# DLRM tower on eight cores: near factors and x1 in PSUM, three banks for ScalarE, the MLP's dense part inside the last fold

## The chip, the cores and the metric

The kernel runs on the eight cores of one Trainium2 chip. Each core works on 64 of the 512 batch rows and the cores exchange nothing, so the time of a run is that of its slowest core. The metric is device microseconds of the slowest core, the median of several runs.

## The reference, cut to what matters

39 embedding tables are looked up, and two layers of a compressed interaction network (CIN) and a three-layer MLP follow. D is 16, and M is 39.

```python
e = jnp.stack([tbl_f[ids[:, f]] for f in range(39)], axis=1)      # [512, 39, 16], = x0

def _cin_layer(x0, xk, W, b):
    out = jnp.einsum('bhd,bmd,shm->bsd', xk, x0, W) + b[None, :, None]
    return jax.nn.relu(out)
x1 = _cin_layer(x0, x0, W1, b1)        # W1 [128, 39, 39]
x2 = _cin_layer(x0, x1, W2, b2)        # W2 [128, 128, 39]
z = concat([x1.sum(-1), x2.sum(-1)])
h = concat([z, dense_ctx])             # 256 + 16
h = relu(h @ W_top1 + b_top1); h = relu(h @ W_top2 + b_top2); y = h @ W_top3
```

## The kernel before, in words

A core's 64 rows times D = 16 give 1024 columns, which are eight tiles of 128. The tiles stand in five units of 1, 1, 2, 2 and 2 tiles (`UNIT_TILES`), numbered 0 to 4; the tiles are numbered 0 to 7. The x0 of a unit is prepared as a whole, and layer 2 runs tile by tile.

**Rows of the tables.** GpSimd issues indirect gathers (L327 for units 0 and 1, L334 for the rest). The x0 of units 0 and 1 is laid out on chip: VectorE masks the gathered rows (L743), TensorE spreads them with selection matrices (L390, L399), and ScalarE copies the near factors to SBUF (L639). Units 2 to 4 go through a DRAM scratch: SyncE stores the gathered rows (L271) and reads them back as `near` (L287) and as seven `far` slices (L291). Each unit from 3 on needs five gathers. Two are issued ahead, and `GATHERS_BEHIND` (L96) puts the other eight behind GpSimd's additions of certain tiles: an entry (tile, j) puts them behind addition j of that tile.

**Layer 1** of a unit is seven products near x far on VectorE (`multiply_pairs`, L682), seven matmuls that add them up in the bank `x1_ps` (`layer1`, L437), and two ReLUs on ScalarE (L598 gives `x1_hi` in a rounded format, L599 gives `x1` in SBUF). VectorE then makes `x1_lo` = x1 - x1_hi (L687) and sums x1 over d (L690).

**Layer 2** of a tile has ten groups g0 to g9 of four (the last: three) fields. A group is three matmuls of 512 columns into one bank: hi x hi (L472), hi x lo (L473) and, once `x1_lo` is there, lo x hi (L477). `KINDS` says who takes a group from its bank: "V" groups go to VectorE, which multiplies by x0 and adds up (L706, L709), "A" groups go to ScalarE (L612, four multiplications a group), whose products GpSimd adds (L351, five additions in a full tile). V groups rotate over three banks `yv`, A groups over four banks `ya`, and one of these is also taken for each fold. The fold of a tile (`sum_x2`) transposes GpSimd's and VectorE's sums into one bank (L493, L500, L506); it is issued behind group 6 of the next tile (group 8 in tile 1), and ScalarE's ReLU (L620) and VectorE's sum over d (L714) follow. All eight PSUM banks are taken.

**What sets the order.** Each engine runs its own list in program order, with semaphores between the engines. Within a unit the slot number `at` counts groups from the unit's start, and the tables `T_AT`, `X0_AT`, `PAIRS_AT`, `L1_AT`, `RELU_AT`, `LO_AT` and `P1_AT` say behind or ahead of which slot the next unit's transposes, x0 copies, pair products, layer-1 matmuls, ReLUs, differences and sums are issued.

**Start and end.** Before its first data TensorE runs matmuls on a constant tile (L384): ten, seven more once the first gathers are issued, and one behind the first layout. The MLP comes last: eight records each of dense (L517), p1 (L519) and p2 matmuls (L522), then L530, L535 and L537. A matmul of 4-byte data has two records in the profile, so "x2" is one matmul.

Of the kernel before, what the change touches and what calls it, by code (L numbers as in the profile page):

```python
# [6 lines left out]
P = 128  # L7
# [14 lines left out]
def build_tower(nc, dense_t, ids_base, table, routes, spread, w1_both, b_cin, w2_t, w_top1, b_top1,  # L22
# [52 lines left out]
    V_RING, A_RING = 3, 4  # L75
# [7 lines left out]
    T_AT = [None, 4, 4, 4]  # L83
    X0_AT = [0, 4, 5, 5]
    PAIRS_AT = [[0] * FAR_HEAD + [1] * (KT - FAR_HEAD), [5, 5, 6, 8, 8, 8, 8]] + [[5, 6, 7, 8, 9, 10, 11]] * 2
    L1_AT = [[6, 6, 6, 6, 7, 7, 7], [7, 7, 8, 9, 9, 9, 9]] + [[9, 10, 11, 12, 13, 14, 15]] * 2
    RELU_AT = [7, 9, 16, 16]
    LO_AT = [7, 9, 17, 17]
    P1_AT = 5
# [6 lines left out]
    GATHERS_BEHIND = {(0, 0): 2, (0, 1): 1, (2, 0): 1, (2, 1): 1, (2, 2): 1, (3, 0): 1, (3, 1): 1}  # L96
    assert GATHERS_AHEAD + sum(GATHERS_BEHIND.values()) == sum(n for _, _, n in SHAPES[ON_CHIP + 1:])

    WARM_UPS, WARM_COLS = (10, 7, 1), 256
# [4 lines left out]
    assert C1 == A_RING and C2 < V_RING and S == P  # L104
# [19 lines left out]
    with ctx:  # L124
# [37 lines left out]
        x1 = sb("x1", [S, NS])  # L162
# [21 lines left out]
        x1_ps = pb("x1_ps", [P, GM * S])  # L184
        x0_ps = x1_ps[:, 0:UN_MOST // P * FIELDS]
# [3 lines left out]
        far_ps = [[ya[t // FAR_PER_BANK][0:KR, t % FAR_PER_BANK * P:(t % FAR_PER_BANK + 1) * P] for t in range(KT)],  # L189
                  [(yv[V_RING - 1] if t < FAR_HEAD else x1_ps)[0:KR, t % FAR_HEAD * P:(t % FAR_HEAD + 1) * P]  # L190
                   for t in range(KT)]]
        h1_ps = [bank[:, 0:BATCH] for bank in ya]
        h2_ps = [bank[:, 0:BATCH] for bank in yv[0:C2]]
        y_ps = yv[C2][0:1, 0:BATCH]
# [186 lines left out]
        def _(pe):  # L381
# [25 lines left out]
            def lay_out_first():  # L407
                lay_out_near(0)
                warm_up(WARM_UPS[2])
# [4 lines left out]
            def lay_out_second(part):  # L414

                if part == 0:
                    pe.wait_ge(near_set, 2)
                    pe.wait_ge(x1_done, 1)
# [6 lines left out]
            def transpose_x0(u):  # L425
                pe.wait_ge(near_in[u], 16 * KS)
                pe.wait_ge(x1_done, u)
# [52 lines left out]
            def sum_x2(tile):  # L480
# [62 lines left out]
            warm_up(WARM_UPS[1])  # L543
            pe.wait_ge(routes_in, 16)
# [41 lines left out]
        def _(act):  # L586
# [7 lines left out]
            def relu_x1(u):  # L594
# [4 lines left out]
                nc.scalar.activation(x1[:, unit_cols(u)], out, ACT.Relu, bias=b1c).then_inc(x1_done, 1)  # L599
# [40 lines left out]

            copy_near(0)
# [233 lines left out]
```

## Time and profile before

| what | value |
|---|---|
| median of 3 runs | 117.98 us (117.47 to 119.76) |
| profiled execution, its own time | 117.74 us |
| span of its slowest core (core 5) | 115.9 us |
| spans of the eight cores | 107.3 to 115.9 us |
| busy on core 5 (span 115.9 us) | PE 106.8, DVE 69.9, ACT 66.3, POOL 70.3 us |

The span runs from the first to the last instruction of a core in the profiled execution; 1.84 us of the time lie around it. PE is TensorE (PEld: its weight loads), DVE is VectorE, ACT is ScalarE, POOL is GpSimd and SP is SyncE. PEclk is TensorE's granted clock in tenths of 2.4 GHz, so that 9 or more is 2.4 GHz and 5 is 1.2 GHz.

### The profile page before, as it was taken

Reading aid. Unit: us, or ns where it says so; the run is one execution under the profiler, and the core shown is the slowest. Engines: PE = TensorE matmul, PEld = TensorE weight load, DVE = VectorE, ACT = ScalarE, POOL = GpSimd, SP = SyncE. Lnnn points to the kernel's source line nnn. Section 1 sums busy time; section 2 is a strip of 40 time slices with the busy share of each in tenths; the row PEclk is TensorE's granted clock in tenths of the full one; section 3 lists DMA queues with packets and bytes.
Section 4 is the critical chain, followed back from the end, with each engine's and each line's share of the span. In section 5 each row is a group of like instructions: output and inputs, shape, how many; then the busy total and the mean of one; then the engine's idle time right before and its main releaser. Section 6 shows DMA issues by size and latency. Waiting matters only on the chain.

```text
span 115.9 us, 1691 instructions; the slowest of 8 cores (107.3 to 115.9 us)
## 1 busy us (share of the span) xinstructions
PE 106.8 (92%) x493; PEld 86.1 (74%) x493; DVE 69.9 (60%) x195; ACT 66.3 (57%) x222; POOL 70.3 (61%) x65
## 2 busy tenths in 40 slices
PE   5995899999999999689999999199999999999993
PEld 4883698876788787367886687079888878877891
DVE  0005384229954899939899867316692876866310
ACT  4000442467077996059873889444838888788321
POOL 1788041770988898404999999904736669848000
PEclk9999955555599999999999999967999999999999
DMA  3699994132552145000001000479800000000000
GB/s 27 141 201 236 259 287 168 17 22 35 156 157 20 28 128 188 7 6 0 3 3 15 8 6 6 68 211 216 223 3 3 0 3 0 0 0 0 6 0 0
DMA packets 9794, 8.27 MB, mean 71 GB/s; under 512 B 4745, under 2 KB 8713, under 8 KB 9785
## 3 DMA queue, kind: packets, MB, share of 16 engines
q1 hardware_dynamic: 9145, 8.00, 28.4%
q0 software_dynamic: 640, 0.17, 2.1%
q8 instruction: 4, 0.07, 0.2%
q14 instruction: 5, 0.04, 0.1%
HBM read 7.97 MB, written 0.20 MB: 70 GB/s over the span
## 4 chain that ended last, share of the span: by engine, by line
PE 58%; DMA 13%; POOL 11%; DVE 8%; issue 3%; ACT 3%; SPq 1%; POOLq 0%
POOL psum_g L351 8%; PE x_ps L437 8%; DMA routes_sb<-routes 7%; PE ya L472 7%; PE ya L473 6%; PE ya L477 6%; DVE far L682 5%; PE yv L472 5%; PE yv L477 5%; PE yv L473 5%; POOL rows L334 3%; DMA near<-x_scratch 3%; PE yv L390 3%; DMA rows<-table,ids_sb 2%; PE ya L399 2%
## 5 line engine op out<-in xcount | busy, mean ns | idle before, releaser
L612 ACT ACTIVATE prod<-ya,x 128x128 f32<-128x128 f32 x187 | 52.1, 382 | 15.7 <-PE ya L477 13.5
L351 POOL TENSOR_TENSOR psum_g<-psum_g,prod 128x512 f32<-128x512 f32 x29 | 37.6, 1298 | 10.1 <-ACT prod L612 7.8
L709 DVE SCALAR_TENSOR_TENSOR acc<-yv,x,acc 128x128 f32<-128x128 f32 x109 | 31.0, 342 | 9.4 <-PE yv L477 9.4
L472 PE MATMUL ya<-w_hi,x_hi 128*128 128x512 f32 (+1 forms) x47 | 22.3, 474 | 0.6 <-ACT x_hi L598 0.6
L682 DVE TENSOR_TENSOR far<-near,far 120x256 f32<-120x256 f32 x21 | 18.0, 891 | 5.9 <-DMA far<-x_scratch 5.9
L334 POOL DMA_INDIRECT rows<-table,ids_sb x15 | 15.3, 1018 | 6.9 <-PE x_ps L437 4.0
L473 PE MATMUL ya<-w_lo,x_hi 128*128 128x512 f32 (+1 forms) x47 | 19.4, 414 | 0.0
L477 PE MATMUL ya<-w_hi,x_lo 128*128 128x512 f32 (+1 forms) x47 | 19.4, 412 | 0.0
L437 PE MATMUL x_ps<-far,w1s 120*128 120x256 f32 (+1 forms) x70 | 17.9, 376 | 1.0 <-DVE far L682 1.0
L351 POOL TENSOR_TENSOR psum_g<-prod 128x512 f32<-128x512 f32 x8 | 10.7, 1332 | 13.2 <-ACT prod L612 13.1
L437 PEld LDWEIGHTS x_ps<-far,w1s 120*128 120x128 f32 x70 | 12.4, 217 | 4.5 <-DVE far L682 3.1
L472 PE MATMUL yv<-w_hi,x_hi 128*128 128x512 f32 (+1 forms) x33 | 14.9, 451 | 0.0
L473 PE MATMUL yv<-w_lo,x_hi 128*128 128x512 f32 (+1 forms) x33 | 13.3, 404 | 0.0
L477 PE MATMUL yv<-w_hi,x_lo 128*128 128x512 f32 (+1 forms) x33 | 13.3, 404 | 0.0
L472 PEld LDWEIGHTS ya<-w_hi,x_hi 128*128 128x128 f32 x47 | 9.5, 202 | 2.6 <-ACT x_hi L598 1.0
L477 PEld LDWEIGHTS ya<-w_hi,x_lo 128*128 128x128 f32 x47 | 9.4, 200 | 2.2
L384 PE MATMUL x_ps<-warm 128*128 128x256 f32 x36 | 9.9, 436 | 1.2 <-DVE warm L733 1.2
L473 PEld LDWEIGHTS ya<-w_lo,x_hi 128*128 128x128 f32 x47 | 9.3, 198 | 1.3
L384 PEld LDWEIGHTS x_ps<-warm 128*128 128x128 f32 x36 | 7.8, 222 | 2.6 <-DVE warm L733 1.2
L472 PEld LDWEIGHTS yv<-w_hi,x_hi 128*128 128x128 f32 x33 | 6.6, 200 | 1.6 <-issue 0.2
L473 PEld LDWEIGHTS yv<-w_lo,x_hi 128*128 128x128 f32 x33 | 6.7, 202 | 1.4
L477 PEld LDWEIGHTS yv<-w_hi,x_lo 128*128 128x128 f32 x33 | 6.6, 201 | 1.3
(71 smaller groups left out, 95.2 us busy)
## 6 DMA issues: line engine op xcount, KB each, us to landing
w<-w_t SPq DMA_DIRECT2D x4, 512.0 KB, 7.7
far<-x_scratch SPq DMA_DIRECT2D x9, 160.0 KB
far<-x_scratch SPq DMA_DIRECT2D x9, 120.0 KB
wt<-w_top SPq DMA_DIRECT2D x2, 512.0 KB, 6.1
w<-w_both SPq DMA_DIRECT2D x1, 840.0 KB, 8.4
w<-w_t SPq DMA_DIRECT2D x1, 448.0 KB, 9.4
near<-x_scratch SPq DMA_DIRECT2D x9, 40.0 KB
rows<-table,ids_sb POOLq DMA_INDIRECT x15, 2.6
```

The costliest lines, as they stand in the source:

```text
L334: nc.gpsimd.indirect_dma_start(out=rows[u][:, j * D:(j + 1) * D], out_offset=None, in_=table, in_offset=bass.IndirectOffsetOnAxis(ap=ids_s ...
L351: nc.gpsimd.tensor_tensor(out, before, pr[:, j + 1, :], ALU.add).then_inc(added, 1)
L384: nc.tensor.matmul(out, warm[:, 0:P], warm[:, 0:out.shape[1]], start=True, stop=True)
L390: last = nc.tensor.matmul(near_ps[u], picks[lo:hi, j].rearrange("p k m -> p (k m)"), masked[lo:hi, j].rearrange("p b d -> p (b d)"), start ...
L399: last = nc.tensor.matmul(far_ps[u][t], spread_sb[:, t, :], x0m, start=True, stop=True)
L437: last = nc.tensor.matmul(x1_ps[:, 0:UNIT_TILES[u] * P], w1s[:, t, :], far[u][:, t, :], start=(t == 0), stop=(t == KT - 1))
L472: nc.tensor.matmul(out, hi, w2_hi[:, cols], start=True, stop=False)
L473: nc.tensor.matmul(out, hi, w2_lo[:, cols], start=False, stop=False)
L477: nc.tensor.matmul(out, x1_lo[:, tile * P:(tile + 1) * P], w2_hi[:, cols], start=False, stop=True).then_inc(yv_full if KINDS[tile][g] == " ...
L612: last = nc.scalar.activation(prod[:, tile % PROD_BUFS, k, j * S:(j + 1) * S], bank[:, j * S:(j + 1) * S], ACT.Copy, scale=x0_scalar(tile, ...
L682: nc.vector.tensor_tensor(far[u][:, t, :], near[u][:], factors, ALU.mult).then_inc(pairs_done, 1)
L709: nc.vector.scalar_tensor_tensor(out=half, in0=y, scalar=x, in1=half, op0=ALU.mult, op1=ALU.add).then_inc(macs, 1)
```

## The change

The near factors of units 2 to 4 are copied by ScalarE into a PSUM bank (`set_near`), and the pair products read them there. The second ReLU writes x1 back into its own bank, and the difference and the sum over d read it there; the sum now follows the difference directly. The bank for this is taken from the `ya` ring, which has three banks instead of four. Transposes, pair products and layer-1 matmuls of unit 2 are issued one slot earlier in some places. Two gathers of unit 4 move from tile 3 to tile 1, and its other three stay with tile 2. The constant matmuls at the start are 10 + 5, then 2 and 1 behind the landing of the first two gathers, and 1 as before. The dense part of the MLP's first layer is issued within the last fold, into four banks that are free by then.

```diff
-    V_RING, A_RING = 3, 4
+    V_RING, A_RING = 3, 3
-    T_AT = [None, 4, 4, 4]
+    T_AT = [None, 3, 4, 4]
-    PAIRS_AT = [[0] * FAR_HEAD + [1] * (KT - FAR_HEAD), [5, 5, 6, 8, 8, 8, 8]] + [[5, 6, 7, 8, 9, 10, 11]] * 2
-    L1_AT = [[6, 6, 6, 6, 7, 7, 7], [7, 7, 8, 9, 9, 9, 9]] + [[9, 10, 11, 12, 13, 14, 15]] * 2
+    PAIRS_AT = [[0] * FAR_HEAD + [1] * (KT - FAR_HEAD), [4, 4, 5, 7, 7, 7, 7]] + [[5, 6, 7, 8, 9, 10, 11]] * 2
+    L1_AT = [[6, 6, 6, 6, 7, 7, 7], [6, 6, 7, 8, 8, 9, 9]] + [[9, 10, 11, 12, 13, 14, 15]] * 2
-    P1_AT = 5
+    NEAR_AT = [None, 3, 3, 3]
-    GATHERS_BEHIND = {(0, 0): 2, (0, 1): 1, (2, 0): 1, (2, 1): 1, (2, 2): 1, (3, 0): 1, (3, 1): 1}
+    GATHERS_BEHIND = {(0, 0): 2, (0, 1): 1, (1, 0): 1, (1, 1): 1, (2, 0): 1, (2, 1): 1, (2, 2): 1}
-    WARM_UPS, WARM_COLS = (10, 7, 1), 256
+    WARM_UPS, WARM_COLS = (10, 5, 2, 1, 1), 256
...
-        x1 = sb("x1", [S, NS])
...
+        near_bank = pb("near_bank", [P, GM * S])
...
-        h1_ps = [bank[:, 0:BATCH] for bank in ya]
-        h2_ps = [bank[:, 0:BATCH] for bank in yv[0:C2]]
-        y_ps = yv[C2][0:1, 0:BATCH]
+        v_last = [yv[(v_before[LAST] + k) % V_RING] for k in range(NV[LAST])]
+        a_last = [ya[at_a["products", LAST, g] % A_RING] for g, _ in A_GROUPS[LAST]]
+        H1_V = 1, 2
+        h1_ps = [bank[:, 0:BATCH] for bank in
+                 (near_bank, v_last[H1_V[0]], v_last[H1_V[1]], ya[at_a["x2", LAST - 1, 0] % A_RING])]
+        h2_ps = [bank[:, 0:BATCH] for bank in a_last[-2:]]
+        y_ps = v_last[-1][0:1, 0:BATCH]
...
             def transpose_x0(u):
                 pe.wait_ge(near_in[u], 16 * KS)
-                pe.wait_ge(x1_done, u)
+                pe.wait_ge(lo_done, u)
+                pe.wait_ge(p1_done, u)
...
                 for q in range(GM):
                     nc.tensor.matmul(out, psum_g[:, tile % 2, q * S:(q + 1) * S], eye_sb[:],
                                      is_transpose=True, start=(len(left) == 0 and q == 0), stop=False)
+                if tile == LAST:
+                    mlp_dense()
                 for k in left[-1:]:
                     add_product(k)
...
+            def mlp_dense():
+                pe.wait_ge(mlp_in, 16 * 7)
+                pe.wait_ge(pairs_done, UNITS * KT)
+                pe.wait_ge(macs, ops_through[v_before[LAST] + H1_V[1]])
+                pe.wait_ge(x2_set, LAST)
+                for c in range(C1):
+                    nc.tensor.matmul(h1_ps[c], wt1_dense[:, c * P:(c + 1) * P], dense[:], start=True, stop=False)
             def mlp():
                 sum_x2(LAST)
-                pe.wait_ge(mlp_in, 16 * 7)
                 pe.wait_ge(p1_done, UNITS)
-                pe.wait_ge(x2_set, LAST)
-                pe.wait_ge(prod_done, a_before[TILES])
-                for c in range(C1):
-                    nc.tensor.matmul(h1_ps[c], wt1_dense[:, c * P:(c + 1) * P], dense[:], start=True, stop=False)
...
             warm_up(WARM_UPS[1])
+            for j in range(2):
+                pe.wait_ge(rows_first_in[j], 16)
+                warm_up(WARM_UPS[2 + j])
...
-                nc.scalar.activation(x1[:, unit_cols(u)], out, ACT.Relu, bias=b1c).then_inc(x1_done, 1)
+                nc.scalar.activation(out, out, ACT.Relu, bias=b1c).then_inc(x1_done, 1)
...
+            def set_near(u):
+                act.wait_ge(near_in[u], 16 * KS)
+                act.wait_ge(pairs_done, (u if u > ON_CHIP else 1) * KT)
+                nc.scalar.copy(near_bank[0:KR, 0:UNIT_TILES[u] * P], near[u][:]).then_inc(near_set, 1)
...
+                    if u + 1 < UNITS and at == NEAR_AT[u]:
+                        set_near(u + 1)
...
-                factors = far[u][:, t, :] if u >= ON_CHIP else far_ps[u][t]
-                nc.vector.tensor_tensor(far[u][:, t, :], near[u][:], factors, ALU.mult).then_inc(pairs_done, 1)
+                if u < ON_CHIP:
+                    near_of, far_of = near[u][:], far_ps[u][t]
+                else:
+                    near_of, far_of = near_bank[0:KR, 0:UNIT_TILES[u] * P], far[u][:, t, :]
+                nc.vector.tensor_tensor(far[u][:, t, :], near_of, far_of, ALU.mult).then_inc(pairs_done, 1)
...
-                nc.vector.tensor_tensor(x1_lo[:, cols], x1[:, cols], x1_hi[:, cols], ALU.subtract).then_inc(lo_done, 1)
+                nc.vector.tensor_tensor(x1_lo[:, cols], x1_ps[:, 0:UNIT_TILES[u] * P], x1_hi[:, cols],
+                                        ALU.subtract).then_inc(lo_done, 1)
```

The second `lay_out_second` wait, the bank of the seventh far slice of unit 0 (now `near_bank`) and the call of `sum_x1` behind each `split_lo` change in the same way.

## Rows read from the trace of the kernel before

**Rows 1.** The cores view: span and mean granted clock.

```profile
core 0: 109.3 us, clock 0.969
```

**Rows 2.** The page's slices on core 5: granted TensorE clock, 2.9 us a slice.

```profile
PEclk9999955555599999999999999967999999999999
```

**Rows 3.** Timeline of TensorE, core 5: start us, duration us, instruction [idle before].

```profile
1.20 9.17 PE L384 MATMUL x_ps<-warm 128*128 128x256 f32 x34 [1.20 <-DVE warm L733]
12.03 1.07 PE L390 MATMUL yv<-masked,picks 128*120 128x128 f32 x6 [1.66 <-DVE masked L743]
...
20.95 0.78 PE L472 MATMUL ya<-w_hi,x_hi 128*128 128x512 f32 x1
...
36.61 0.39 PE L472 MATMUL ya<-w_hi,x_hi 128*128 128x512 f32 x1
```

**Rows 4.** The same on core 0.

```profile
11.00 1.07 PE L390 MATMUL yv<-masked,picks 128*120 128x128 f32 x6 [0.21 <-issue]
...
17.01 0.48 PE L472 MATMUL ya<-w_hi,x_hi 128*128 128x512 f32 x1
...
27.82 0.39 PE L472 MATMUL ya<-w_hi,x_hi 128*128 128x512 f32 x1
```

**Rows 5.** The first gathers on core 5: microseconds from issue to landing, least/median/most.

```profile
DMA to landing us min/median/max: 5.9/6.9/8.0
```

**Rows 6.** Timeline of TensorE, core 5, layer 1 of unit 2.

```profile
45.82 0.60 PE L437 MATMUL x_ps<-far,w1s 120*128 120x256 f32 x2
...
48.08 1.13 PE L437 MATMUL x_ps<-far,w1s 120*128 120x256 f32 x4 [0.71 <-DVE far L682]
```

**Rows 7.** Timeline of VectorE, core 5, the same stretch.

```profile
42.26 1.11 DVE L709 SCALAR_TENSOR_TENSOR acc<-yv,x,acc 128x128 f32<-128x128 f32 x4
43.30 5.06 DVE L682 TENSOR_TENSOR far<-near,far 120x256 f32<-120x256 f32 x5
```

**Rows 8.** Timeline of GpSimd, core 5, the same stretch.

```profile
41.91 5.83 POOL L351 TENSOR_TENSOR psum_g<-psum_g,prod 128x512 f32<-128x512 f32 x4 [0.19 <-ACT prod L612]
```

**Rows 9.** The tile far on core 5: durations ns least/median/most.

```profile
L682 DVE TENSOR_TENSOR far<-near,far x21: 408/730/1987, 40.9 to 85.9; 120x256 f32<-120x256 f32 x21
...
L682 DVE TENSOR_TENSOR far<-near,yv x4: 280/281/290, 26.1 to 26.7; 120x128 f32<-120x128 f32 x4
```

**Rows 10.** Timeline of TensorE, core 5, first tile of unit 3.

```profile
75.51 0.31 PE L429 MATMUL x_ps<-routes_sb,near 40*128 40x40 f32 x2 [2.70 <-DMA near<-x_scratch]
...
79.38 0.53 PE L472 MATMUL ya<-w_hi,x_hi 128*128 128x512 f32 x1
```

**Rows 11.** The same on core 0.

```profile
69.40 0.31 PE L429 MATMUL x_ps<-routes_sb,near 40*128 40x40 f32 x2 [1.03 <-DMA near<-x_scratch]
...
71.71 0.47 PE L472 MATMUL ya<-w_hi,x_hi 128*128 128x512 f32 x1
```

**Rows 12.** Timeline of GpSimd, core 5, the last gather of unit 4.

```profile
67.59 0.96 POOL L334 DMA_INDIRECT rows<-table,ids_sb  x1 [0.16 <-POOL psum_g L351]
```

**Rows 13.** Waits on core 0: waiting line, releaser: us in total, times, longest.

```profile
PE x_ps L437 <- DVE far L682: 2.6, 4, 0.7
```

**Rows 14.** Timeline of GpSimd, core 0, additions of tile 1.

```profile
36.30 5.51 POOL L351 TENSOR_TENSOR psum_g<-psum_g,prod 128x512 f32<-128x512 f32 x4
```

**Rows 15.** Timeline of TensorE, core 0, tile 1 and the start of unit 2.

```profile
29.64 0.50 PE L477 MATMUL ya<-w_hi,x_lo 128*128 128x512 f32 x1 [0.73 <-DVE x_lo L687]
...
43.41 0.79 PE L472 MATMUL ya<-w_hi,x_hi 128*128 128x512 f32 x1 [0.56 <-ACT x_hi L598]
...
49.91 0.32 PE L429 MATMUL x_ps<-routes_sb,near 40*128 40x40 f32 x2
```

**Rows 16.** Waits on core 5 in the last fold.

```profile
PEld x_ps L493 <- ACT prod L612: 0.3, 1, 0.3
```

**Rows 17.** The chain that ended last, core 5: start us, length us, what.

```profile
108.76 1.03 PE ya L517 x8
```

**Rows 18.** Timeline of VectorE, core 5, the last sum over d.

```profile
109.20 0.29 DVE L714 TENSOR_REDUCE p_t<-x 128x8 f32<-128x128 f32 x1 [1.35 <-ACT x L620]
```

More of the change, by code:

```diff
@@ L103, in build_tower @@
     DENSE = dense_t.shape[0]
-    assert C1 == A_RING and C2 < V_RING and S == P
+    assert C1 == A_RING + 1 and C2 < V_RING and S == P
     ring_a = []
@@ L188, in build_tower @@
         FAR_PER_BANK = 2
-        far_ps = [[ya[t // FAR_PER_BANK][0:KR, t % FAR_PER_BANK * P:(t % FAR_PER_BANK + 1) * P] for t in range(KT)],
+        far_ps = [[(ya + [near_bank])[t // FAR_PER_BANK][0:KR, t % FAR_PER_BANK * P:(t % FAR_PER_BANK + 1) * P] for t in range(KT)],
                   [(yv[V_RING - 1] if t < FAR_HEAD else x1_ps)[0:KR, t % FAR_HEAD * P:(t % FAR_HEAD + 1) * P]
                    for t in range(KT)]]
-        h1_ps = [bank[:, 0:BATCH] for bank in ya]
-        h2_ps = [bank[:, 0:BATCH] for bank in yv[0:C2]]
-        y_ps = yv[C2][0:1, 0:BATCH]
+        v_last = [yv[(v_before[LAST] + k) % V_RING] for k in range(NV[LAST])]
+        a_last = [ya[at_a["products", LAST, g] % A_RING] for g, _ in A_GROUPS[LAST]]
+        H1_V = 1, 2
+        assert v_last[H1_V[0]] is not v_last[H1_V[1]] and v_last[-1] is v_last[0]
+        h1_ps = [bank[:, 0:BATCH] for bank in
+                 (near_bank, v_last[H1_V[0]], v_last[H1_V[1]], ya[at_a["x2", LAST - 1, 0] % A_RING])]
+        assert at_a["x2", LAST - 1, 0] == len(ring_a) - A_RING and C2 == 2
+        h2_ps = [bank[:, 0:BATCH] for bank in a_last[-2:]]
+        y_ps = v_last[-1][0:1, 0:BATCH]
         ids_in = sem("ids_in")
@@ L408, in lay_out_first @@
                 lay_out_near(0)
-                warm_up(WARM_UPS[2])
+                warm_up(WARM_UPS[4])
                 pe.wait_ge(near_set, 1)
@@ L417, in lay_out_second @@
                     pe.wait_ge(near_set, 2)
-                    pe.wait_ge(x1_done, 1)
+                    pe.wait_ge(lo_done, 1)
+                    pe.wait_ge(p1_done, 1)
                     transpose_first(1)
@@ L677, in multiply_pairs @@
                 elif t == 0:
-                    dve.wait_ge(near_in[u], 16 * KS)
+                    dve.wait_ge(near_set, u + 1)
                 if u >= ON_CHIP and t in FAR_FIRSTS[u]:
                     dve.wait_ge(far_in[u][FAR_FIRSTS[u].index(t)], 16 * KS)
-                factors = far[u][:, t, :] if u >= ON_CHIP else far_ps[u][t]
-                nc.vector.tensor_tensor(far[u][:, t, :], near[u][:], factors, ALU.mult).then_inc(pairs_done, 1)
+                if u < ON_CHIP:
[3 more added lines that the diff above has]
+                nc.vector.tensor_tensor(far[u][:, t, :], near_of, far_of, ALU.mult).then_inc(pairs_done, 1)
             def split_lo(u):
@@ L686, in split_lo @@
                 cols = unit_cols(u)
-                nc.vector.tensor_tensor(x1_lo[:, cols], x1[:, cols], x1_hi[:, cols], ALU.subtract).then_inc(lo_done, 1)
+                nc.vector.tensor_tensor(x1_lo[:, cols], x1_ps[:, 0:UNIT_TILES[u] * P], x1_hi[:, cols],
+                                        ALU.subtract).then_inc(lo_done, 1)
             def sum_x1(u):
                 nc.vector.tensor_reduce(p1_t[:, UNIT_START[u] * TB:(UNIT_START[u] + UNIT_TILES[u]) * TB],
-                                        x1[:, unit_cols(u)].rearrange("s (b d) -> s b d", d=D), AX,
+                                        x1_ps[:, 0:UNIT_TILES[u] * P].rearrange("s (b d) -> s b d", d=D), AX,
                                         ALU.add).then_inc(p1_done, 1)
@@ L759, in _ @@
             split_lo(0)
+            sum_x1(0)
             split_w2_lo(2)
@@ L772, in _ @@
                     at = (tile - UNIT_START[u]) * NG + g
-                    if at == P1_AT:
-                        sum_x1(u)
                     if u + 1 < UNITS:
@@ L780, in _ @@
                             split_lo(u + 1)
+                            sum_x1(u + 1)
             sum_x2(LAST)
```

## The prediction

> **What bounds the kernel now.** I read the cores view first. The spans differ: core 5 sets the time with 115.9 us, while core 0 needs 109.3 us for the same work, and its mean granted clock is higher [rows 1]. The slices of core 5 say where that happens: the granted clock falls to 1.2 GHz from about 14 to 32 us and again, in part, at 75 us [rows 2]. So I read core 5 for the end and core 0 as the yardstick of a core with a fast clock at the start. TensorE is busy for 106.8 of 115.9 us, so what can be had is its idle time and its slow stretches. The timeline of TensorE shows five places.
>
> First, the start. On core 5 TensorE's constant matmuls end at 10.37 us, it idles 1.66 us, and the clock falls some 2 us after it starts again at 12.03 us [rows 2, 3]. From the first layout to the first layer-2 matmul core 5 takes 20.95 - 12.03 = 8.92 us, core 0 takes 17.01 - 11.00 = 6.01 us. From there to the first matmul of tile 1 they take 15.66 and 10.81 us [rows 3, 4]. The slow clock costs core 5 2.91 + 4.85 = 7.76 us here.
>
> Second, layer 1 of unit 2. TensorE waits for VectorE's pair products; on core 0 these waits sum to 2.6 us [rows 13]. VectorE's pairs are slow only at times: 408 ns at the least, 1987 ns at the most, for one shape [rows 9]. Five of them took 5.06 us while GpSimd was adding, at one pair per 1.0 us [rows 7, 8]. Four multiply-adds of VectorE with one factor in PSUM, beside the same additions, took 1.11 us, the usual 0.28 us each [rows 7, 8]. Two inputs in SBUF beside GpSimd is what the slow ones share.
>
> Third, after those waits core 0's clock is slow: the 15 matmuls from 43.41 to 49.91 us take 6.50 us [rows 15]. Fourth, the near factors of unit 4 come late: TensorE idles 2.70 us for them on core 5, 1.03 us on core 0 [rows 10, 11]. Fifth, on core 5 the clock falls behind that wait: from the transposes to the first matmul behind the fold it takes 79.38 - 75.51 = 3.87 us, against 71.71 - 69.40 = 2.31 us on core 0, so 1.56 us more [rows 10, 11].
>
> **The change part by part, on core 5.**
>
> *Pairs with near in PSUM, issued a slot earlier.* A pair of 256 columns has not been run from PSUM. At 128 columns it takes 280 ns [rows 9]; twice that, 560 ns, is the upper bound, and 408 ns, the least of the present form, is the nearest row. Successive instructions overlap, as the multiply-adds do at 0.28 us of pitch [rows 7], so I take 0.35 us of pitch. Five pairs then need 1.75 instead of 5.06 us and are ready at 43.30 + 1.75 = 45.05 us, before TensorE comes to its fourth layer-1 matmul at 45.82 us [rows 6]. The last three matmuls follow at 0.25 us each (half of the 0.60 us row is the pipeline's end), so the seventh is issued near 46.6 us instead of 48.08 + 0.35 = 48.43 us: 1.85 us gained, between 1.0 (560 ns a pair) and 2.0. The waits are replaced by TensorE's own work, so nothing is late next.
>
> The Trainium skill, page VectorE: DVE Perf Modes, section on the TRN2 errata, gives VectorE a fixed 120 cycles for a PSUM source and 58 for an SBUF source. That speaks against the edit: an estimate from it is 62 cycles at 0.96 GHz, 65 ns more a pair. Here 128 columns from PSUM take 280 ns and 256 from SBUF take 408 ns, 1 ns a column, which leaves no such step [rows 9]. By the page the five pairs would end 0.3 us later, and the margin before TensorE would be 0.45 instead of 0.77 us.
>
> *ScalarE's copy of near* is an extra instruction of 120x256 three times, about the 0.5 us that its other 256-column passes take, so 1.5 us on an engine that is busy for 66 of 116 us. It stands ahead of group 3's products and waits for near's landing. What is queued behind it are ScalarE's products, and TensorE waits for those when the A banks are full. VectorE's difference and sum over d, with one input in PSUM, gain up to 1 us each beside GpSimd; I count none of it on core 5.
>
> *Gathers of unit 4 earlier.* GpSimd's list for tile 1 takes two gathers at 0.96 + 0.16 us each [rows 12]. On core 0 the additions of tile 1 end at 36.30 + 5.51 = 41.81 us, so now at 44.05 us [rows 14]. TensorE needs them for the fold of tile 1. Its unit 2 would start at 43.41 us less 0.7 us (the wait for x1_lo, 0.73 us) and 3.4 us (the 2.6 us of waits, and that three matmuls which wait take 0.25 us more each), near 39.3 us [rows 13, 15]. Its five groups to the transposes would take some 3.6 us (6.50 us at the full clock), two more bring 44.6 us. The margin is 0.5 us. It costs nothing if that holds and up to 2.2 us if it does not; I take 0.3. The last gather of unit 4 is behind the third addition of tile 2 then: 44.05 + 3 x 1.38 + 2 x 1.12 = 50.4 us. From the last gather to the arrival of near takes 75.51 - 67.59 = 7.9 us [rows 10, 12], so near is there at 58.3 us. TensorE needs it at 39.3 + (68.4 - 43.4) - 3 = 61.3 us [rows 11, 15]. The wait of 2.70 us on core 5 goes, and with it the 1.56 us of slow clock. SyncE's later loads (the MLP weights) only move ahead.
>
> *Start.* Fifteen constant matmuls end about 0.9 us sooner, near 9.5 us. The first gather is issued at 3.1 us and lands at most 8.0 us later [rows 5], at 11.1 us; the second is asked for 1.4 us later at most and lands sooner after; three more matmuls follow. One costs 0.43 to 0.55 us (9.17 us for 17 of them, the first ones at the low clock [rows 3]), so the first layout starts near 12.5 instead of 12.03 us: 0.5 us lost, between 0.2 and 1.6. In return the work from 11.1 us on has no gap, where the present kernel has its gap right up to 12.03 us. Core 0 idled 0.21 us and kept its clock [rows 4]. I forecast that the clock holds, which is worth the 7.76 us. Its bounds are 0 and 7.76; I take the upper one since the gap now lies before the dense part and not before the light layout matmuls.
>
> *Three banks in the A ring.* A bank must be emptied while two further A groups are filled. All that ScalarE does is 66.3 us for 47 A groups, at most 1.4 us a group, and TensorE is busy for 106.8 us with them and the rest, 2.3 us a group. The ring holds on average; where groups come in pairs it may not. Between 0 and 2 us over the kernel, I take 0.
>
> *Dense matmuls inside the last fold.* They are 1.03 us of TensorE [rows 17]. The cover should be the wait for the last products, but that wait is 0.3 us [rows 16]. Before, dense and the eight p1 matmuls of the same length ran until 108.76 + 2 x 1.03 = 110.82 us, while the sum over d ended at 109.20 + 0.29 = 109.49 us [rows 17, 18]: the moved matmuls already lay beside ScalarE's and VectorE's last steps, 1.33 us ahead of TensorE. Moved, they delay the fold, and that sum ends near 110.4 us, where p1 ends too. Gain 0.3 to loss 0.2; I take 0.
>
> **The sum.** 1.85 + 2.70 + 1.56 + 7.76 = 13.9 us gained, 0.5 + 0.3 lost: 115.9 - 13.1 = 102.8 us of span. The check is core 0: 109.3 us, less 0.7 (x1_lo), 3.4 (pairs), 2.9 (its 6.50 us at about half), 1.0 (near), 0.7 (late pairs in unit 3), plus 0.8, is 101.4 us, and a start 1.1 us later makes 102.3 us on core 5. I take 102.5 us. The profiled execution took 117.74 us, 1.84 us more than its span, so the time is 104.4 us; its own time is 0.24 us below the median of the runs, 117.98 us, which I let stand.
>
> **The rivals.**
>
> *The clock still falls at the start on one core.* For it: an idle of about 1.6 us stays on core 5, only earlier, and one core in eight is enough. Against it: denser work behind it. Price: 2.9 us if it recovers by the first layer-2 matmul, 7.8 us as on core 5 now. Times 107.3 to 112.2 us.
>
> *GpSimd becomes the bound.* The margins of 0.5 us at the folds fail, and up to 2.2 us are given back: 106.6 us.
>
> *The pairs stay slow from PSUM.* Then core 0's waits and slow clock stay, 0.7 + 3.4 + 2.9 + 0.7 us: 112 us. Against it stand the multiply-adds [rows 7].
>
> *The A ring and the copy of near lock ScalarE and TensorE together.* ScalarE stands at the copy until near lands, its products are late, and TensorE waits for a bank. Each such wait costs up to a group's 1.4 us. It decides, against the 117.98 us, from 10 of them on, of 47 A groups; at every fourth, 12 waits, it is 16.8 us and 121.2 us, slower. Against it: ScalarE is idle for 43% of the span, and the copy stands a slot or more behind near's landing in the sums above.
>
> **How the numbers follow.** Forecast 0.58; clock falls at the start 0.27; GpSimd 0.09; slow pairs 0.03; lock 0.03. The forecast's own range is 102.6 to 106 us. For 8 in 10 the low end is that, and the high end reaches into the slow-clock case, to 109.8 us. A change within 2% is about what a measurement of this kernel cannot tell from none. Faster by more than that 0.95, within it 0.02, slower 0.03.
>
> **What would show it.** Right: pairs at 408 to 450 ns, all of them; no wait of TensorE for near in unit 3; no slice at 1.2 GHz on the slowest core; dense matmuls gone from the end with the distance from the fold's end to the last instruction 1 us shorter but the fold 1 us longer. Wrong: a TensorE wait for a product in mid-tile (ring), for an addition in a fold (GpSimd), or slow slices at 14 us.

## The result, and the profile after

The changed kernel takes 104.33 us (median of 4 runs, 103.52 to 105.26), the kernel before 117.72 us beside it (117.24 to 119.76): a ratio of 0.883, 95% interval 0.872 to 0.894. The profiled execution took 104.85 us, with a span of 103.0 us on its slowest core; two further runs took 103.73 and 106.99 us, the latter with core 3 at 105.2 us and a mean clock of 0.962. (One later run of it, at 115.35 us, had all four cores of a die above 110 us; the ratios leave such a run out.) The cores view has the span and the mean granted clock of each core, to be held against [rows 1] and the 115.9 us of core 5:

```profile
core 0: 101.4 us, clock 1.000
core 1: 103.0 us, clock 0.983
...
core 4: 100.7 us, clock 1.000
core 5: 102.1 us, clock 0.996
core 6: 100.4 us, clock 1.000
```

Core 5 was the slowest before and isn't any more. Core 1 is, and the page's slices show why: TensorE still falls to 1.2 GHz once, only for a shorter time than in [rows 2].

```profile
PEclk9999995799999999999999999999999999999999
```

TensorE's timeline on core 5 can be laid beside [rows 3, 6, 10] line by line (start us, duration us, instruction):

```profile
11.44 1.56 PE L391 MATMUL x_ps<-warm 128*128 128x256 f32 x6 [1.30 <-DMA rows_first<-table,ids_sb]
12.84 1.01 PE L397 MATMUL yv<-masked,picks 128*120 128x128 f32 x6
...
18.77 0.48 PE L481 MATMUL ya<-w_hi,x_hi 128*128 128x512 f32 x1
...
29.59 0.39 PE L481 MATMUL ya<-w_hi,x_hi 128*128 128x512 f32 x1
...
41.25 0.50 PE L481 MATMUL ya<-w_hi,x_hi 128*128 128x512 f32 x1 [0.56 <-ACT x_hi L616]
...
63.32 0.32 PE L438 MATMUL x_ps<-routes_sb,near 40*128 40x40 f32 x2
...
65.64 0.48 PE L481 MATMUL ya<-w_hi,x_hi 128*128 128x512 f32 x1
...
93.21 0.66 PE L502 MATMUL x_ps<-eye_sb,prod 128*128 128x128 f32 x4
```

The differences between these rows and their like before add up to the whole gain of core 5:

| stage of TensorE, core 5 | before, us | after, us | difference |
|---|---|---|---|
| start to first layout | 12.03 | 12.84 | +0.81 |
| to the first layer-2 matmul | 8.92 | 5.93 | -2.99 |
| to the first matmul of tile 1 | 15.66 | 10.82 | -4.84 |
| to the first of unit 2 | 13.16 | 11.66 | -1.50 |
| to the transposes for unit 4 | 25.74 | 22.07 | -3.67 |
| to the matmul behind that fold | 3.87 | 2.32 | -1.55 |
| to the last fold | 27.66 | 27.57 | -0.09 |
| to the end of the span | 8.86 | 8.89 | +0.03 |

Before, unit 2's first matmul started at 49.77 us and the last fold at 107.04 us.

The tile far on core 5 (least, median and greatest duration in ns; VectorE's pairs) answers to [rows 9]. All 21 pairs take the same time now:

```profile
L711 DVE TENSOR_TENSOR far<-near_bank,far x21: 410/415/425, 33.6 to 71.1; 120x256 f32<-120x256 f32 x21
```

### The profile page after: what moved, and what is told of

It is laid out like the page before. It is cut to its first block, busy times and chain, and to the rows that moved or that the text cites. A ratio compares the mean times of both kernels' runs of the same rounds, so it can differ in the third digit from the quotient of the medians.

```text
span 103.0 us, 1702 instructions; the slowest of 8 cores (100.4 to 103.0 us)
## 1 busy us (share of the span) xinstructions
PE 98.6 (96%) x495; PEld 81.4 (79%) x495; DVE 59.9 (58%) x195; ACT 66.3 (64%) x225; POOL 71.1 (69%) x65
## 4 chain that ended last, share of the span: by engine, by line
PE 92%; ACT 4%; issue 2%; DVE 0%
PE ya L481 11%; PE x_ps L446 11%; PE ya L482 10%; PE ya L486 10%; PE x_ps L391 10%; PE yv L481 7%; PE yv L486 7%; PE yv L482 7%; PE yv L397 3%; PE ya L509 3%; ACT prod L630 2%; PE ya L545 2%; PE ya L406 2%; PE ya L517 1%; PE x_ps L502 1%
## 5 line engine op out<-in xcount | busy, mean ns | idle before, releaser
L341 POOL DMA_INDIRECT rows<-table,ids_sb x15 | 16.7, 1114 | 5.8 <-PE x_ps L446 2.9
L486 PE MATMUL ya<-w_hi,x_lo 128*128 128x512 f32 (+1 forms) x47 | 18.5, 393 | 0.0
L482 PE MATMUL ya<-w_lo,x_hi 128*128 128x512 f32 (+1 forms) x47 | 18.5, 393 | 0.0
L446 PE MATMUL x_ps<-far,w1s 120*128 120x256 f32 (+1 forms) x70 | 17.0, 365 | 0.0
L481 PE MATMUL yv<-w_hi,x_hi 128*128 128x512 f32 (+1 forms) x33 | 14.1, 429 | 0.0
L486 PE MATMUL yv<-w_hi,x_lo 128*128 128x512 f32 (+1 forms) x33 | 12.6, 383 | 0.0
L482 PE MATMUL yv<-w_lo,x_hi 128*128 128x512 f32 (+1 forms) x33 | 12.6, 382 | 0.0
L391 PE MATMUL x_ps<-warm 128*128 128x256 f32 x38 | 11.0, 453 | 1.2 <-DVE warm L763 1.2
L711 DVE TENSOR_TENSOR far<-near_bank,far 120x256 f32<-120x256 f32 x21 | 8.0, 416 | 0.0
L760 DVE TENSOR_TENSOR w_lo<-w,w_hi 128x1024 fp32r<-128x1024 f32 (+2 forms) x5 | 6.8, 1387 | 1.4 <-issue 1.4
```

The source lines that it names most:

```text
L341: nc.gpsimd.indirect_dma_start(out=rows[u][:, j * D:(j + 1) * D], out_offset=None, in_=table, in_offset=bass.IndirectOffsetOnAxis(ap=ids_s ...
L391: nc.tensor.matmul(out, warm[:, 0:P], warm[:, 0:out.shape[1]], start=True, stop=True)
L446: last = nc.tensor.matmul(x1_ps[:, 0:UNIT_TILES[u] * P], w1s[:, t, :], far[u][:, t, :], start=(t == 0), stop=(t == KT - 1))
L481: nc.tensor.matmul(out, hi, w2_hi[:, cols], start=True, stop=False)
L482: nc.tensor.matmul(out, hi, w2_lo[:, cols], start=False, stop=False)
L486: nc.tensor.matmul(out, x1_lo[:, tile * P:(tile + 1) * P], w2_hi[:, cols], start=False, stop=True).then_inc(yv_full if KINDS[tile][g] == " ...
```

## The experiments

The kernels of experiments 1 and 8 and the first ones of 4 and 7 ran on one chip, those of 2 and 6 and the second of 7 on another, those of 3 and 5 and the second of 4 on a third; the kernel before took 115.38, 115.26 and 115.56 us there. So I compare times on one chip, and between chips the cores' spans above all. A fallen core is one whose TensorE clock fell to 1.2 GHz for a stretch. Where cores fall to 1.2 GHz at random, the median says little, and the spans of the cores at a full clock say more.

**1. Start as before.**

```
-    WARM_UPS, WARM_COLS = (10, 5, 2, 1, 1), 256
+    WARM_UPS, WARM_COLS = (10, 7, 1), 256
...
-            for j in range(2):
-                pe.wait_ge(rows_first_in[j], 16)
-                warm_up(WARM_UPS[2 + j])
```

> The changed kernel with the constant matmuls of before (10 and 7 together, 1 behind the first layout; no waits for the first gathers). Theory (the clock at the start is a term of its own, 7.8 us on the slowest core): at least one core shows 1.2 GHz slices near 14 us again, the slowest span is 105 to 110 us and the time 107 to 112 us. Rival A (the start costs nothing, the gain was all in the pairs and gathers): 104.3 us within 1 us, and no slow slices. The first layout then starts 0.3 to 0.5 us sooner than in the changed kernel on cores whose clock holds, so their spans are that much shorter.

Measured: 108.13 us (104.91 to 108.42). In the profile six cores need 100.0 to 101.7 us, core 4 104.3 and core 7 106.4 us. Core 7's timelines of TensorE and of ScalarE:

```profile
10.68 1.07 PE L397 MATMUL yv<-masked,picks 128*120 128x128 f32 x6 [0.32 <-issue]
11.68 0.70 PE L391 MATMUL x_ps<-warm 128*128 128x256 f32 x2
13.98 2.49 PE L406 MATMUL ya<-near,spread_sb 40*120 40x128 f32 x12 [1.60 <-ACT near L654]
```

```profile
13.66 0.27 ACT L654 COPY near<-yv 120x128 f32<-120x128 f32 x1 [11.63 <-remote]
```

The idle time ahead of the first layout, to which I had put down the slow clock, is only 0.32 us here. The clock fell all the same. The idle time in front of it is another one: TensorE waits 1.60 us for ScalarE's copy of the first near factors, which starts 1.9 us after the layout matmuls have ended (10.68 + 1.07 = 11.75 us). Core 4 waits 1.42 us there and falls too, core 5 0.91 us and keeps its clock. The new start doesn't stand out from the old one here: on the same chip the kernel of experiment 8, which has the new start, took 107.43 us (103.54 to 117.63). The idle time of 1.66 us ahead of the layout that core 5 had before [rows 3] didn't come up in this profile, so its effect isn't tested by it.

**2. The change once more, and with cover for that wait.** The control is the changed kernel, unaltered. The other has two more constant matmuls between the first layout and the wait for the copy (the expectations call one, with its two records, a pair):

```
-    WARM_UPS, WARM_COLS = (10, 5, 2, 1, 1), 256
+    WARM_UPS, WARM_COLS = (10, 5, 2, 1, 3), 256
```

> The changed kernel once more, unaltered, as the control on this chip. Theory (a ScalarE copy of the first near factors that comes late on single cores, and with it a fall of the clock at 14 to 19 us there, is all that separates its cores): cores on which TensorE never waits for that copy have clock 1.000 and 100.4 to 101.8 us of span, as in the profile after; a core with such a wait above 0.5 us has a clock of 0.96 to 0.99 and 103 to 106 us. Rival (the spans differ for another reason, such as the gathers' landing): spans above 102.5 us with clock 1.000 and no such wait.

> Two constant matmul pairs more behind the first layout (4 TensorE instructions, 0.58 us a pair at the fast clock by 36 in 10.43 us, so 1.16 us more in front of the spread). Theory (the clock falls on single cores because TensorE idles 0.7 to 2.0 us there while the near copy is late): the wait is covered up to some 1.3 us, no core falls to 1.2 GHz at 15 to 19 us, all cores come within 101.4 to 103.2 us, and the time is 103.5 to 105 us in every run, with a smaller spread than the changed kernel and about its median. Rival (the clock falls there whatever TensorE has to do): clocks of 0.96 to 0.99 still appear on one or two cores of a profile, and every core is 1.16 us longer besides, so the median is 105.5 us or more.

Measured on one chip: the control 107.39 us (104.86 to 115.35), the covered kernel 104.11 us (104.02 to 104.24) over six runs each, the latter 0.921 of the kernel before (0.916 to 0.926). In the control's profile the one core with a near wait, core 3, is the one that fell (1.05 us of wait, 105.2 us, clock 0.968):

```profile
12.60 0.70 PE L391 MATMUL x_ps<-warm 128*128 128x256 f32 x2
14.35 0.91 PE L406 MATMUL ya<-near,spread_sb 40*120 40x128 f32 x6 [1.05 <-ACT near L657]
```

In the covered kernel the copy is as late on core 1. It starts at 13.22 us there, some 1.5 us behind the layout, but TensorE idles for 0.37 us only and keeps its clock:

```profile
11.61 1.56 PE L391 MATMUL x_ps<-warm 128*128 128x256 f32 x6
13.54 1.57 PE L406 MATMUL ya<-near,spread_sb 40*120 40x128 f32 x12 [0.37 <-ACT near L657]
```

In all its runs the cores lie within 100.7 to 102.4 us. The price is up to 0.86 us on a core whose copy is in time, 0.43 us a matmul: one of them is the 0.70 us row of the control, three are the 1.56 us row here. The expectation's 0.58 us is an average over a start whose first matmuls are slower. The quickest run of the change, 103.52 us on another chip, was 0.5 us quicker than this kernel ever was. What the cover takes away is the fall: core 1 of the change stands 1.6 us above the median of the other cores beside it, core 7 of experiment 1 5.6 us. Whether it works by the shorter wait or by the added work ahead of it isn't separated.

**3. The old start with that cover, and half the cover.**

```
-    WARM_UPS, WARM_COLS = (10, 5, 2, 1, 3), 256
+    WARM_UPS, WARM_COLS = (10, 7, 3), 256
```

is the old start, with the loop over rows_first_in taken out as in 1; half the cover is

```
-    WARM_UPS, WARM_COLS = (10, 5, 2, 1, 3), 256
+    WARM_UPS, WARM_COLS = (10, 5, 2, 1, 2), 256
```

> v2_cover with the constant matmuls ahead of the first layout as before (17, in two bursts, none behind the landing of the first rows), and the two added pairs behind the layout kept. It tells which of two places of idle time lowers the clock on single cores. Theory A (only the late near copy behind the layout does it): no core falls, 103.5 to 104.3 us in all runs, since the old start is up to 0.5 us earlier. Theory B, the prediction's (the gap right ahead of the layout, up to 1.7 us as on core 5 before, does it): one or two cores in a profile fall to 1.2 GHz at 14 to 20 us, have clocks of 0.93 to 0.98, and the median is 105.5 us or more.

> v2_cover with one added pair instead of two: 0.58 us less in front of the spread on every core. Theory (the near copy is up to 1.6 us later than the end of the change's own constant matmuls, and what remains as idle decides): most runs at 103.5 us, but in some a core idles 0.5 to 1.0 us and its clock falls, 105 us or more. Rival (one pair is cover enough): all runs at 103.4 to 103.7 us, 0.5 us under v2_cover.

Measured: 103.79 us (103.36 to 104.18) and 103.89 us (103.67 to 104.19), four runs each, no fallen core in either profile nor a core above 102.4 us in any run. In the profile of half the cover TensorE waits for no first copy, so that its four quick runs are all that speaks for it. With the cover, the change's start (with its matmuls behind the landing of the first gathers) gives nothing over the old one. On core 7 of the old start TensorE was idle for 1.41 us ahead of the layout, and its clock was 1.000:

```profile
11.65 1.07 PE L397 MATMUL yv<-masked,picks 128*120 128x128 f32 x6 [1.41 <-DVE masked L770]
12.66 1.56 PE L391 MATMUL x_ps<-warm 128*128 128x256 f32 x6
```

**4. Pairs from SBUF.** First on the change itself, then, with TensorE's clock held, on the covered kernel:

```
-                    dve.wait_ge(near_set, u + 1)
+                    dve.wait_ge(near_in[u], 16 * KS)
...
-                    near_of, far_of = near_bank[0:KR, 0:UNIT_TILES[u] * P], far[u][:, t, :]
+                    near_of, far_of = near[u][:], far[u][:, t, :]
-                    if u + 1 < UNITS and at == NEAR_AT[u]:
-                        set_near(u + 1)
```

> The changed kernel with the pair products reading near from SBUF again, and no copy of near; everything else as changed. Theory (two SBUF inputs beside GpSimd are slow): pairs of 408 to 2000 ns again; TensorE waits for them 1 to 3 us in layer 1 of unit 2, its clock then falls on several cores, and the time is 108 to 112 us. Rival B (the earlier slots and gathers were what removed the wait, PSUM was not needed): pairs may be slow, but TensorE does not wait, 104.3 us within 1 us.

> The kernel of v2_cover (the change with two more constant matmul pairs behind the first layout: 104.02 to 104.24 us in six runs, cores 101.0 to 102.4 us) with one part undone: VectorE's pairs read near from SBUF again, and ScalarE's copies into PSUM are gone. Theory (near in PSUM saves TensorE its waits for pairs, and without it these waits come back without a fall of the clock): six waits of TensorE for far of 0.2 to 0.7 us each, 2 to 3 us in all as on core 1 of e2_near_sbuf, pairs from 409 to about 2100 ns, every core 1.5 to 2.5 us longer, time 105.6 to 106.8 us. Prediction as I wrote it (the waits are worth 3.4 us and drag a slow clock of 2.9 us behind them): 107.5 us or more. Rival (the pairs are hidden since they start a slot earlier): 104.0 to 104.6 us.

Measured: 110.98 us (105.86 to 119.99, with fallen cores) and 106.38 us (106.17 to 110.1). With the clock at 1.000, seven of the eight cores need 103.8 to 105.0 us, 104.2 us in the mean, against a mean of 101.5 us in the covered kernel, which ran on another chip. On the same chip the kernel with half the cover, one matmul or 0.43 us less, had a quickest run of 103.67 us: 106.17 - 103.67 - 0.43 = 2.1 us for the slow pairs. Core 0's waits show it, beside the tile far of that core:

```profile
PEld x_ps L446 <- DVE far L709: 3.0, 6, 0.7
```

```profile
L709 DVE TENSOR_TENSOR far<-near,far x21: 409/1093/2170, 33.5 to 74.3; 120x256 f32<-120x256 f32 x21
```

The slow pairs are back and TensorE's weight loads wait for them six times, 3.0 us in all. In this profile these waits cost no clock; in one of the other four runs core 5 had a clock of 0.984 and needed 108.3 us. Core 3, at 107.1 us, has nine waits of 6.5 us together: its four pairs of one stretch took 5.31 us beside GpSimd's additions, on core 0 3.22 us. So slow pairs also spread the cores. The Trainium skill, page Advanced Engine Details and Errata, section GPSIMD Details, says that GpSimd shares a read and a write interface with VectorE and conflicts with VectorE instructions that have two SBUF inputs; the trace agrees, with 2170 ns at most from SBUF and 425 ns from PSUM.

**5. x1 in SBUF**, on the covered kernel:

```
-                nc.scalar.activation(out, out, ACT.Relu, bias=b1c).then_inc(x1_done, 1)
+                nc.scalar.activation(x1[:, unit_cols(u)], out, ACT.Relu, bias=b1c).then_inc(x1_done, 1)
-                nc.vector.tensor_tensor(x1_lo[:, cols], x1_ps[:, 0:UNIT_TILES[u] * P], x1_hi[:, cols],
+                nc.vector.tensor_tensor(x1_lo[:, cols], x1[:, cols], x1_hi[:, cols],
...
```

The buffer `x1` comes back, and the sum over d reads it too.

> v2_cover with one part undone: x1 goes to SBUF again, so that VectorE's difference x1_lo and its sum over d have two or one inputs in SBUF. Theory (x1 in PSUM shortens x1_lo from 1 us to 0.3 us beside GpSimd, and TensorE waited 0.7 us for it in unit 1 before): a wait of TensorE for x_lo of 0.3 to 0.7 us comes back once, x_lo takes up to 1.2 us at times, cores 0.5 to 0.9 us longer, time 104.6 to 105.0 us. Rival (the earlier slots of unit 2 have already made x1 early enough): 104.0 to 104.3 us and no such wait above 0.2 us.

Measured: 105.26 us (105.1 to 105.37), cores 101.7 to 103.6 us, and 0.3 us above the upper end that I expected. Over all runs the cores need 102.8 us in the mean, against 101.75 us in the covered kernel, which ran on another chip; against half the cover on the same chip the time is 105.26 - 103.89 - 0.43 = 0.94 us longer. So the part is worth about 1 us. Core 1's timeline: x1_lo takes 1.52 us there and 0.28 us in the changed kernel, a weight load waits 1.14 us for it, and TensorE's matmuls stand still for 0.7 us, as on every core.

```profile
29.82 1.52 DVE L717 TENSOR_TENSOR x_lo<-x,x_hi 128x128 fp32r<-128x128 f32 x1
31.39 0.19 PEld L487 LDWEIGHTS ya<-w_hi,x_lo 128*128 128x128 f32 x1 [1.14 <-DVE x_lo L717]
```

**6. Two parts alone on the kernel before**: three A banks, and near in PSUM.

```
-    V_RING, A_RING = 3, 4
+    V_RING, A_RING = 3, 3
...
+        near_bank = pb("near_bank", [P, GM * S])
...
+                nc.scalar.copy(near_bank[0:KR, 0:UNIT_TILES[u] * P], near[u][:]).then_inc(near_set, 1)
-                nc.vector.tensor_tensor(far[u][:, t, :], near[u][:], factors, ALU.mult).then_inc(pairs_done, 1)
+                near_of = near[u][:] if u < ON_CHIP else near_bank[0:KR, 0:UNIT_TILES[u] * P]
+                nc.vector.tensor_tensor(far[u][:, t, :], near_of, factors, ALU.mult).then_inc(pairs_done, 1)
```

> The kernel before with two things alone: three A banks, and near copied into the spare bank from which the pairs read it. Start, gathers, slots, dense matmuls and x1 stay as before. Theory (slow pairs are worth their waits and the slow clock behind them): pairs at 408 to 450 ns all over, no wait of TensorE for a pair in unit 2 (2.6 us on core 0 before), and the cores whose clock held at the start 3 to 6 us under their like before, so 103.5 to 106 us; near is still late for unit 4 (1.0 to 2.7 us). The slowest cores still have the slow start, so the median gains 3 to 6 us on the kernel before of this chip: ratio 0.95 to 0.97. Rival (the pair waits were only moved, and TensorE loses the time at the near wait or at an A bank instead): waits of TensorE for near above 3 us or for a product, and a ratio above 0.98.

Measured: 114.55 us (111.75 to 117.44) beside 115.26 us. The two can't be told apart, since the slowest cores are those that fell at the start. In the profile core 0 needs 104.6 us where it needed 109.3 us [rows 1], and core 4 104.6 us where it needed 110.0 us. Cores 1 and 3 need 110.4 and 112.8 us. Core 3's slices and the wait that has grown:

```profile
PEclk9999975599999999999999999558999999999999
```

```profile
71.64 0.43 PE L430 MATMUL x_ps<-routes_sb,near 40*128 40x40 f32 x2 [3.96 <-DMA near<-x_scratch]
```

Without the rest of the change, the PSUM pairs are worth some 5 us on a core whose clock held at the start, and nearly nothing on the time. No core has a slow slice at 45 to 55 us any more, where six of eight had one before. The wait for near of unit 4 is 1.7 to 4.0 us now, on core 0 1.80 us where it was 1.03 us [rows 11]. The longest are those of the two cores that fell at the start, about 4.0 us each.

**7. Gathers as before (the first new line), and gathers crowded into tile 1 (the second).**

```
-    GATHERS_BEHIND = {(0, 0): 2, (0, 1): 1, (1, 0): 1, (1, 1): 1, (2, 0): 1, (2, 1): 1, (2, 2): 1}
+    GATHERS_BEHIND = {(0, 0): 2, (0, 1): 1, (2, 0): 1, (2, 1): 1, (2, 2): 1, (3, 0): 1, (3, 1): 1}
+    GATHERS_BEHIND = {(0, 0): 2, (0, 1): 1, (1, 0): 2, (1, 1): 3}
```

> The changed kernel with unit 4's gathers where they were (three behind additions of tile 2, two of tile 3). Theory: near of unit 4 lands 6 to 8 us later relative to TensorE, which waits for it 2 to 6 us in unit 3 (longer than the 1.0 to 2.9 us of before, since the rest is faster); with the slow clock that follows on some cores 107 to 112 us. Rival C (the wait was a matter of the slow start, and goes with it): no wait, 104.3 us. GpSimd's additions of tile 1 end 2.2 us sooner than in the changed kernel in either case.

> All four gathers of unit 3's and unit 4's lists that stand behind tile 1 and tile 2 are asked for inside tile 1: GpSimd's list for tile 1 has five gathers instead of two of 0.96 to 1.0 us each, so its last addition of tile 1 ends some 3 us later. Theory of the prediction (GpSimd had a margin of 0.5 us at the fold of tile 1): TensorE waits about 2.5 us for an addition in that fold and may lose its clock behind it; the cores come to 103 to 106 us. Rival (the margin is larger than I wrote, or the queue behind catches up): no wait of TensorE for psum_g above 0.5 us, and spans as in the control, 100.4 to 101.8 us on cores without a late near copy.

Measured, as before: 110.98 us (107.15 to 113.52); every core waits 1.8 to 2.9 us for near of unit 4, and the cores with a clock of 1.000 need 102.6 to 104.6 us. Cores 0, 1, 2 and 4 fell behind that wait, to a mean of 0.978 to 0.984. The length of the wait doesn't tell them from the rest: the shortest, on core 4, was followed by a fall, and the longest, on core 7, was not. Core 4's row and then core 7's:

```profile
64.11 0.31 PE L438 MATMUL x_ps<-routes_sb,near 40*128 40x40 f32 x2 [1.84 <-DMA near<-x_scratch]
```

```profile
65.39 0.31 PE L438 MATMUL x_ps<-routes_sb,near 40*128 40x40 f32 x2 [2.87 <-DMA near<-x_scratch]
```

Measured, crowded: 107.78 us (107.21 to 110.11), ratio 0.951 (0.936 to 0.967). Seven cores wait 2.3 to 2.4 us once for GpSimd, core 1, which fell at the start, 1.4 us. Of the seven only core 0's clock falls behind it. Core 2, with a clock of 1.000, needs 102.9 us:

```profile
PE ya L509 <- POOL psum_g L358: 2.4, 1, 2.4
```

Three gathers more, at 1.26 us each with their gaps, are 3.8 us; a wait of 2.4 us leaves 1.4 us of margin in the changed kernel. Core 5's timeline in the changed kernel says nearly the same, 46.70 - (42.72 + 2.73) = 1.25 us:

```profile
42.72 2.73 POOL L358 TENSOR_TENSOR psum_g<-psum_g,prod 128x512 f32<-128x512 f32 x2
...
46.70 0.60 PE L509 MATMUL ya<-eye_sb,psum_g 128*128 128x128 f32 x4
```

**8. Dense matmuls behind the fold again.**

```
-                if tile == LAST:
-                    mlp_dense()
...
                 sum_x2(LAST)
+                mlp_dense()
```

> The changed kernel with the dense matmuls issued behind the last fold again, into the same banks. Theory (they only change places with a wait that was already covered): from the last layer-2 matmul to the end of the program within 0.3 us of the changed kernel, time 104.3 us within 0.4 us. Rival D (the move shortens the end): this distance is 0.7 to 1.0 us longer, 105.2 us.

Measured: 107.43 us (103.54 to 117.63), scattered by fallen cores as the change is; its profiled execution is the quickest, 103.54 us with cores of 100.8 to 101.7 us. The end is compared within the profiles, on core 1 of each. From the last layer-2 matmul to the output's DMA, first in the changed kernel, then with dense behind the fold:

```profile
93.75 0.34 PE L486 MATMUL ya<-w_hi,x_lo 128*128 128x384 f32 x1
...
101.50 0.26 SPq L328 DMA_DIRECT2D y_out<-y_sb  x1
```

```profile
92.03 0.34 PE L486 MATMUL ya<-w_hi,x_lo 128*128 128x384 f32 x1
...
99.78 0.26 SPq L328 DMA_DIRECT2D y_out<-y_sb  x1
```

Both are 7.75 us. The move gives nothing and costs nothing there.

## Why the prediction was right, and where it was not

The time was right, 104.4 against 104.33 us, and core 0, my check, came out at the 101.4 us of its sum. There x1_lo and the pairs gave 15.59 - 11.67 = 3.92 us up to unit 2 (4.1 predicted), and the slow clock behind them 6.50 - 3.69 = 2.81 us (2.9 predicted). Core 0 of the changed kernel, to be laid beside [rows 4, 15]:

```profile
28.87 0.39 PE L481 MATMUL ya<-w_hi,x_hi 128*128 128x512 f32 x1
...
40.54 0.50 PE L481 MATMUL ya<-w_hi,x_hi 128*128 128x512 f32 x1 [0.56 <-ACT x_hi L616]
...
44.23 0.31 PE L438 MATMUL x_ps<-routes_sb,near 40*128 40x40 f32 x2
```

That the time itself came so near was in part luck. The core that sets it is now core 1, with a fall that I had forecast away, while core 5 stayed 0.4 us under my 102.5 us, and the next six runs of the same kernel had a median of 107.39 us, above my own range for the forecast though inside that for 8 in 10. Two slips in the sum did no harm: 101.4 and 1.1 are 102.5 and not 102.3 us, and 102.5 + 1.84 is 104.34 us. The steps, on core 5 unless another is named:

*Slow clock at the start: -7.76 us predicted, -2.99 - 4.84 = -7.83 us measured.* The size came from two rows of core 0 and was right. The reason isn't shown. I forecast "that the clock holds" since "the gap now lies before the dense part". The profiles with the new start fit that: eight idle stretches of 0.98 to 1.87 us at that place, four of them (up to 1.30 us) without the cover, came with no fall. But they don't set the new start apart from the old one. With the old start such idle times ahead of the layout, of 1.09 us without the cover (experiment 6, core 2) and of 1.41 us with it, came with no fall either; only those of 1.58 and 1.66 us on cores 3 and 5 of the kernel before did, and none of that length came again without the cover.

A second idle place was missed, behind the layout, where TensorE waits for ScalarE's first copy. Without the cover, eight of nine such waits of 0.69 us and more (in the profiles of the change, of its control and of experiments 1, 4, 6 and 7) were followed by a fall; the ninth, of 0.91 us, was not. The step that the prediction lacked is this wait, and experiments 2 and 3 show it: with the cover no core fell in 14 runs. The test "no slice at 1.2 GHz on the slowest core" therefore failed: core 1 waits 0.69 us, falls, and sets the time. The rival with the falling clock, to which I gave 0.27, is what many later runs of the change were, 106.7 to 108.1 us in four of the control's six. The profiled core 5 gained the whole term because its copy came in time.

*Start later: +0.5 predicted, +0.81 measured*, inside its bounds. TensorE waits 1.30 us for rows on that core.

*Pairs: -1.85 us predicted, -1.50 us measured to unit 2's start*. A further 0.97 us that I hadn't counted on core 5 came in the stage up to the transposes for unit 4 (3.67 less the near wait of 2.70 us), where late pairs had stretched layer 1 of unit 3. The undoing costs 2.1 to 2.7 us at a full clock, and 1.50 + 0.97 = 2.47 us lies within that. The 0.35 us of pitch was right (four pairs in 1.41 us), and so was the value taken against a page: the Trainium skill, page VectorE: DVE Perf Modes, section on the TRN2 errata, puts a PSUM source 62 cycles above an SBUF one, an estimated 65 ns a pair, while the medians of 412 to 416 ns from PSUM on the eight cores stand beside 408 ns for the quickest from SBUF [rows 9].

For core 0 I had added 2.9 us of slow clock behind the pair waits. That is what the trace before showed, but experiment 4 has the same waits without a fall, so the clock doesn't follow from them alone. With three banks and PSUM pairs alone (experiment 6) cores 0 and 4 did gain 4.7 and 5.4 us, and the slow slices at 45 to 55 us went. The late pairs in unit 3, 0.7 us in the sum of core 0, were 1.10 us from its transposes for unit 4 to its last fold (31.01 to 29.91 us). What share the earlier slots of unit 2 have wasn't tested.

*Near of unit 4: -2.70 and -1.56 us predicted, -2.70 and -1.55 us measured.* Experiment 7 brings the wait back on every core. Experiment 6 adds what I hadn't written: without the earlier gathers this wait eats a part of the pairs' gain, 0.8 us on core 0.

*GpSimd: +0.3 us predicted, nothing measured.* The margin was 1.25 to 1.4 us and not 0.5 us.

*x1 in PSUM: "none of it on core 5".* This step failed. Undone on its own, it costs about 1 us on each core. On core 5 before the wait wasn't there, since the slow clock made TensorE late for x1_lo; with the clock restored it would have come up, as it was on core 0, 0.73 us [rows 15]. The rows said so: from the first matmul of tile 1 to unit 2 core 0 took 43.41 - 27.82 = 15.59 us [rows 4, 15] and the slow core 5 13.16 us. So the terms of the clock, the pairs and x1 don't simply add up: a core that gets its clock back gets these waits too. A term read from a slow core was missing for the fast core that it was to become.

*The ring and the dense matmuls: 0 and 0.* TensorE waits for no product in mid-tile in the profiles of the change, so the ring of three held. The dense move is worth nothing on core 1 (7.75 us either way), inside the bounds of 0.3 gained and 0.2 lost; as forecast, the last fold is longer (from 93.21 to 95.64 us, 2.43 us, against 107.04 to 108.38 us, 1.34 us) and what follows is shorter by as much.

Left open: why ScalarE's first copy starts up to 2 us late on single cores. It is that engine's first data instruction after 11 to 12 us of waiting, and the trace names "remote" or the layout matmuls, which had long ended, as its releaser. Nor was it tried whether an idle time of 1.6 us ahead of the layout, which was followed by a fall on core 5 and core 3 before, lowers the clock with the cover behind it; 1.41 us did not. Nor is it known whether it would without the cover in the new start.

## What to carry to other kernels

When a slow clock or a wait is taken off the slowest core, read the waits of a core that never had it: they are what comes up next (here x1_lo, about 1 us, and near of unit 4, up to 2.9 us). When one core of eight sets the time, cover every idle place in a start, the ones of zero length in the profiled run too: 0.43 us of constant matmuls on each core took away falls worth 1.6 to 5.6 us on single ones, and most of the spread between runs with them (103.67 to 104.19 us in four runs; of the versions here I would keep this one). Two operands in SBUF beside a busy GpSimd are worth a PSUM bank, if one is to be had.

## What the hardware showed that I had not expected

ScalarE's first copy can come 1 to 2 us late with nothing in the program to hold it, on one core and not on its neighbours. Whether a clock falls behind an idle stretch isn't settled by its length alone: TensorE fell after 0.69 us in the light work of the spread, and held after 1.87 us ahead of constant matmuls and the layout, on core 1 of the second kernel of experiment 4:

```profile
11.24 1.56 PE L391 MATMUL x_ps<-warm 128*128 128x256 f32 x6 [1.87 <-DMA rows_first<-table,ids_sb]
```

At one and the same place it fell after 1.84 us and held after 2.87 us (experiment 7). The Trainium skill, page TensorE: Matmul & The Clock Gate, Part 1, says that the same kernel measures different numbers of slow matmuls from run to run. The runs here agree in kind: in the control core 3 fell in the profiled execution (0.968) and kept its clock in the third run (1.000). And a copy of 120x256 by ScalarE into PSUM takes 434 to 519 ns, of the size that I had estimated (0.5 us).
